# Two blocks of a graph network kernel joined: the last stage's odd tiles a step ahead, the edge copy moved on ScalarE, gathers without an index limit

## The edit

The last stage's code moves into functions that every engine calls at the end of its convolution code, so there is no block end between the stages. SyncE loads the odd tiles with a signal of their own (`o_lx`), the first four ahead of the end of the convolution. The odd tile of step i+1 is normalised, transposed, multiplied by W and copied with its bias in step i (`ahead`, on ScalarE), the first of them before the batch norm's coefficients exist; both node tiles of a step are then summed and stored together. In the convolution, ScalarE makes the edges' scaled copy `ms` (`edge_bias`) in the step of the matmul that it reads, and not one step later. The gathers have no index limit, and the target indices are clamped by a minimum on VectorE instead of copied; the scatters keep their limit. The pair of `h1n` loads of a step shares one semaphore.

```diff
@@ -295,15 +295,14 @@
         def place_indices(i, k):
 
             nc.vector.tensor_copy(get_idx[k][:, 0:J], src_t[:, cols(i, J)]).then_inc(a_gi, 1)
-            nc.vector.tensor_copy(get_idx[k][:, J:2 * J], dst_t[:, cols(i, J)]).then_inc(a_gi, 1)
+            nc.vector.tensor_scalar(get_idx[k][:, J:2 * J], dst_t[:, cols(i, J)], N - 1, None, ALU.min).then_inc(a_gi, 1)
 
         def gather_half(g, k, first):
 
             for j in range(first, first + J):
                 g.indirect_dma_start(
                     out=xg[k][:, j * D:(j + 1) * D], out_offset=None, in_=x[:, :],
-                    in_offset=bass.IndirectOffsetOnAxis(ap=get_idx[k][:, j:j + 1], axis=0),
-                    bounds_check=N - 1, oob_is_err=False).then_inc(a_get[k], 16)
+                    in_offset=bass.IndirectOffsetOnAxis(ap=get_idx[k][:, j:j + 1], axis=0)).then_inc(a_get[k], 16)
 
...
@@ -1076,7 +1075,7 @@
             return acte_loop[:, i * G:(i + 1) * G] if i < LOOP_END else acte_rest[i - LOOP_END][:, :]
 
         b_get, b_ld = sems("b_get", 4), sems("b_ld", 4)
-        b_h = sems("b_h", 4)
+        b_h = sems("b_h")
         b_gi = sem("b_gi")
         b_abs, b_tr, b_scan = (sem("b_" + n) for n in ("abs", "tr", "scan"))
         b_w = sem("b_w")
...
@@ -1093,6 +1092,240 @@
             return zn[k] if d == 0 else zm[k % 2]
 
         BS, BW, BD, BN, BE = bank[0:2], bank[2], bank[3:5], bank[5:7], bank[7]
...
+        o_ld, o_lx = sems("o_ld", 4), sems("o_lx", 4)
...
+        def last_gpsimd(g):
+            def scatter(i, k, h):
+                hold(g, o_pi, i + 1)
+                hold(g, o_sum[2], i + 1)
+
+                with g.If(late > 0):
+                    g.dma_start(block_rows(acte_d, i), hn[k][:, :]).then_inc(o_keep, 16)
+                    hold(g, o_keep, 16 * i + 16)
+                hold(g, o_st[k], 32 * h + 32)
+                for j in range(J):
+                    g.indirect_dma_start(
+                        out=out[:, :], in_=hn[k][:, j * D:(j + 1) * D],
+                        out_offset=bass.IndirectOffsetOnAxis(ap=put_idx[k][:, j:j + 1], axis=0),
+                        in_offset=None, bounds_check=N - 1, oob_is_err=False).then_inc(o_put[k], 16)
+            g.wait_ge(s_flag, 4)
+            late = g.value_load(any_late[0:1, 0:1])
+            steps(g, EG, scatter, 4, EG - LOOP_END)
+            for k in range(4):
+                g.wait_ge(o_put[k], 64 * ((EG + 3 - k) // 4))
+                g.wait_ge(o_st[k], 32 * ((EG + 3 - k) // 4))
+            late_rows(g, out, acte_d, D, hn[0], o_late, o_pi)
+
+        def last_sync(sp):
+            def odd_rows(i, k, h):
+                wait(sp, o_sum[1], i - 3)
+                sp.dma_start(ox[1][k], rows(x1_d, 2 * i + 1, D)).then_inc(o_lx[k], 16)
+
+            def step(i, k, h):
+                early = isinstance(i, int) and i < 4
+                if not early:
+                    odd_rows(i, k, h)
+                    wait(sp, o_sum[0], i - 3)
+                sp.dma_start(ox[0][k], rows(x1_d, 2 * i, D)).then_inc(o_ld[k], 16)
+                wait(sp, b_an[k], 16 * h + 16)
+                sp.dma_start(oa[k][:, :], block_rows(act_d, i)).then_inc(o_ld[k], 16)
+                wait(sp, o_sum[2], i - 3)
+                sp.dma_start(ox[2][k], block_rows(xe_d, i)).then_inc(o_ld[k], 16)
+            for i in range(4):
+                odd_rows(i, i, 0)
+            wait(sp, b_tr, EG)
+            wait(sp, b_wd, EG)
+            steps(sp, EG, step, 4, EG - LOOP_END)
+
+        def last_vector(dve):
+            def node_rows(i, k, h):
+
+                k2 = k % 2
+                v.tensor_copy(ln[k2][:, :], ln_t[:, cols(i, 3 * J)]).then_inc(o_ln, 1)
+                wait(dve, o_lx[k], 16 * h + 16)
+                if isinstance(i, int) and i < 2:
+                    wait(dve, b_ntr, 2 * EG)
+                wait(dve, o_t, i - 1)
+                wait(dve, o_ln, i + 1)
+                for j in range(J):
+                    row = slice(j * D, (j + 1) * D)
+                    last = v.tensor_scalar(hr[k2][:, row], ox[1][k][:, row], ln[k2][:, j:j + 1],
+                                           ln[k2][:, 2 * J + j:2 * J + j + 1], ALU.mult, ALU.add)
+                last.then_inc(o_r, 1)
+
+            def leaky(i, k, h):
+                wait(dve, o_u, i + 1)
+                v.scalar_tensor_tensor(out=ua[k % 2][:, :], in0=BM[:, :], scalar=biasc[:, :], in1=ua[k % 2][:, :],
+                                       op0=ALU.add, op1=ALU.max).then_inc(o_a, 1)
+
+            def add_rows(i, k, h, n):
+                if n < 2:
+                    if isinstance(i, int) and i < 4:
+                        wait(dve, b_an[k], 16 * ((EG + 3 - k) // 4))
+                    wait(dve, o_st[k], 32 * h)
+                else:
+                    wait(dve, o_put[k], 64 * h)
+                    v.tensor_copy(put_idx[k][:, :], put_t[:, cols(i, J)]).then_inc(o_pi, 1)
+                wait(dve, o_tr[n], i + 1)
+                wait(dve, o_ld[k], 48 * h + 48)
+                v.tensor_tensor(oo[n][k][:, :], BY[n][k % 2][:, :], ox[n][k], ALU.add).then_inc(o_sum[n], 1)
+            def step(i, k, h):
+                if there(back(-1, i, k, h)[0]):
+                    node_rows(*back(-1, i, k, h))
+                if there(i):
+                    leaky(i, k, h)
+                if there(back(1, i, k, h)[0]):
+                    for n in range(3):
+                        add_rows(*back(1, i, k, h), n)
+            node_rows(0, 0, 0)
+
+            c = {n: tile[:, :] for n, tile in small.items()}
...
+            chained(v.reciprocal(c["inv"], c["std"]))
+            chained(v.tensor_tensor(c["scale"], gammac[:, :], c["inv"], ALU.mult))
+            chained(v.tensor_tensor(c["prod"], c["mean"], c["scale"], ALU.mult))
+            v.tensor_tensor(c["shift"], betac[:, :], c["prod"], ALU.subtract).then_inc(o_coef, 1)
+            steps(dve, EG, step, 4, EG - LOOP_END)
+            step(EG, EG % 4, EG // 4)
+        def last_scalar(act):
+            def store(i, k, h, n):
+                wait(act, o_sum[n], i + 1)
+                if isinstance(i, int) and 2 * i + n == NG - 1:
+                    act.wait_ge(o_st[k], 32 * h + 16)
...
+            def ahead(i, k, h):
+                hidden(i, k, h)
+                biased(i, k, h)
+
+            def step(i, k, h):
+                if there(back(2, i, k, h)[0]):
+                    for n in range(2):
+                        store(*back(2, i, k, h), n)
+                if there(i):
+                    for n in (2, 0, 1):
+                        outputs(i, k, h, n)
+                if there(back(-1, i, k, h)[0]):
+                    ahead(*back(-1, i, k, h))
+            act.wait_ge(b_act, EG)
+            ahead(0, 0, 0)
+            act.wait_ge(o_chain, 12)
+            s.activation(small["std"][:, :], small["var"][:, :], ACT.Sqrt, bias=eps_col[:, :]).then_inc(o_std, 1)
+            act.wait_ge(o_coef, 1)
+            steps(act, EG, step, 4, EG - LOOP_END)
+            for i in range(EG, EG + 2):
+                step(i, i % 4, i // 4)
+            for k in range(4):
+                act.wait_ge(o_st[k], 32 * ((EG + 3 - k) // 4))
+
+        def last_tensor(pe):
...
+            def step(i, k, h):
+                if there(back(-1, i, k, h)[0]):
+                    forward(*back(-1, i, k, h))
+                if there(i):
+                    for n in (2, 0, 1):
+                        backward(i, k, h, n)
+                if there(back(-1, i, k, h)[0]):
+                    times_w(*back(-1, i, k, h))
+            pe.wait_ge(b_scan, EG)
+            forward(0, 0, 0)
+            times_w(0, 0, 0)
+            steps(pe, EG, step, 4, EG - LOOP_END)
 
         with nc.Block() as block:
             @block.gpsimd
...
+                            in_offset=bass.IndirectOffsetOnAxis(ap=get_idx[k][:, j:j + 1], axis=0))\
+                          .then_inc(b_get[k], 16)
                 steps(g, EG, step, 4, EG - LOOP_END)
+                last_gpsimd(g)
 
             @block.sync
             def _(sp):
@@ -1119,8 +1353,9 @@
                     for d in range(2):
                         k4 = 2 * (k % 2) + d
                         wait(sp, b_ntr, 2 * i + d - 3)
-                        sp.dma_start(h1n[k4][:, :], rows(h_d, 2 * i + d, D)).then_inc(b_h[k4], 16)
+                        sp.dma_start(h1n[k4][:, :], rows(h_d, 2 * i + d, D)).then_inc(b_h[k % 2], 16)
                 steps(sp, EG, step, 4, EG - LOOP_END)
+                last_sync(sp)
 
             @block.vector
             def _(dve):
...
@@ -1191,6 +1426,7 @@
                 steps(dve, EG, step, 4, EG - LOOP_END)
                 for i in range(EG, EG + 2):
                     step(i, i % 4, i // 4)
+                last_vector(dve)
 
             @block.scalar
             def _(act):
@@ -1213,13 +1449,12 @@
                         store_nodes(*back(3, i, k, h))
                     if there(i):
                         source_rows(i, k, h)
```

(157 more changed lines are left out.)

127 lines of the change are left out of this document (removed).

## What the kernel has to compute

```python
h = jnp.maximum(_layernorm(x, axis=-1), 0.0)
x = x + _L0_gnn_ref(h, edge_weight, src, dst, W1, b1, W2, b2, U1, c1, U2, c2)
h = jnp.maximum(_layernorm(x, axis=-1), 0.0)
x = x + _L1_gnn_ref(h, W, bias, gamma, beta, stack([src, dst]))

# L0: messages over the edges, maximum per target node, update of every node
msg = jax.nn.relu(concatenate([h[src], h[dst], w[:, None]], axis=1) @ W1 + b1) @ W2 + b2
agg = where(deg > 0, jax.ops.segment_max(msg, dst), 0)
return jax.nn.relu(concatenate([h, agg], axis=1) @ U1 + c1) @ U2 + c2

# L1: convolution with self loops, leaky relu, batch norm over all nodes
norm = dinv[src] * dinv[dst]                      # loops appended to src and dst
agg = jax.ops.segment_sum((x @ W)[src] * norm[:, None], dst) + bias
a = jnp.where(agg >= 0, agg, 0.01 * agg)
return (a - mean(a, 0)) * rsqrt(var(a, 0) + 1e-5) * gamma + beta
```

## The kernel as it stood

| | |
|---|---|
| time, median of 3 | 1465.4 us (1464.51 to 1467.6) |
| the profiled execution | 1462.79 us, span 1461.2 us |
| TensorE / VectorE / ScalarE / GpSimd busy | 76% / 75% / 61% / 67% |
| granted TensorE clock, mean | 0.938 |
| first stage, 130 to 840 us | DMA share 0.60, 192 GB/s |
| convolution, 840 to 1170 us | DMA share 0.87 up to 1140 us |
| last stage, 1180 to 1440 us | DMA share 0.93, 319 GB/s |

### Its profile

How to read it: one execution, slowest core, us unless ns; L and a number is a source line. 1 busy time by engine, 2 the same in 40 slices (tenths; PEclk the granted TensorE clock), 3 DMA queues, 4 the chain that set the end, 5 groups by cost and what they waited for, 6 DMA issues and landing times. The chain is left out here.

```text
span 1461.2 us, 25667 instructions
## 1 busy us (share of the span) xinstructions
PE 1110.9 (76%) x5216; PEld 682.7 (47%) x5216; DVE 1102.0 (75%) x2965; ACT 896.8 (61%) x1816; POOL 984.0 (67%) x992
## 2 busy tenths in 40 slices
PE   1299888888988888889879348898888746666660
PEld 0155444554554454545445235666556534444440
DVE  3578787887886877887788438888899978777771
ACT  0268767777776767777677425555555547676661
POOL 2756777777777777777776466665666217777775
PEclk9999989999999989999999769999999979999996
DMA  2447556566566566556565468888999579999992
GB/s 69 124 122 222 188 178 214 181 187 214 184 199 209 184 191 210 188 196 213 186 197 169 153 222 293 292 289 288 293 294 302 187 259 340 331 349 343 345 329 71
DMA packets 185034, 329.02 MB, mean 225 GB/s; under 512 B 34300, under 2 KB 38591, under 8 KB 184985
## 3 DMA queue, kind: packets, MB, share of 16 engines
q1 hardware_dynamic: 109107, 194.14, 40.2%
q10 hardware_dynamic: 44518, 77.85, 14.6%
q0 software_dynamic: 31360, 56.51, 14.0%
HBM read 194.09 MB, written 142.05 MB: 230 GB/s over the span
## 5 line engine op out<-in xcount | busy, mean ns | idle before, releaser
L303 POOL DMA_INDIRECT xg<-in_x,get_idx x392 | 395.4, 1009 | 156.6 <-issue 111.3
L1104 POOL DMA_INDIRECT xg<-h_d,get_idx x196 | 195.2, 996 | 115.8 <-issue 72.2
L1315 POOL DMA_INDIRECT out_x<-hn,put_idx x196 | 193.5, 987 | 110.2 <-DVE put_idx L1398 51.7
L687 POOL DMA_INDIRECT h_d<-he,put_idx x196 | 197.9, 1009 | 84.1 <-issue 52.4
L288 DVE BATCH_NORM_STATS2 st<-xg 128x6 f32<-128x256 f32 x196 | 69.7, 419 | 125.9 <-DMA xg<-in_x,get_idx 125.9
L932 ACT ACTIVATE hn<-xn,nb,rs 128x128 f32<-128x128 f32 x392 | 160.4, 483 | 1.1 <-DVE nb L842 1.1
L900 ACT ACTIVATE h1n<-x1n,rs 128x128 f32<-128x128 f32 x392 | 155.6, 481 | 1.7 <-DVE rs L771 1.7
L1227 ACT ACTIVATE hn<-bank,biasc_slope 128x512 f32<-128x512 f32 x98 | 67.4, 688 | 133.1 <-PE bank L1272 133.1
L994 PE MATMUL bank<-u,zn 128*128 128x128 f32 x784 | 123.5, 305 | 0.0
L994 PEld LDWEIGHTS bank<-u,zn 128*128 128x128 f32 x784 | 103.8, 206 | 23.9 <-issue 23.9
L1026 PE MATMUL bank<-tn,u1a 128*128 128x512 f32 x196 | 110.4, 647 | 0.9 <-ACT zn L944 0.9
(11 more groups left out here) (197 smaller groups left out, 2737.9 us busy)
## 6 DMA issues: line engine op xcount, KB each, us to landing
xn<-in_x SPq DMA_DIRECT2D x98, 256.0 KB, 3.0
x_d<-x1n SPq DMA_DIRECT2D x98, 256.0 KB
h_d<-h1n ACTq DMA_DIRECT2D x98, 256.0 KB, 2.1
h1n<-h_d SPq DMA_DIRECT2D x98, 256.0 KB, 4.2
xg<-x_d SPq DMA_DIRECT2D x98, 256.0 KB
keepb<-pen_d SPq DMA_DIRECT2D x49, 256.0 KB, 5.3
xe_d<-xe SPq DMA_DIRECT2D x49, 256.0 KB, 4.1
he_d<-he ACTq DMA_DIRECT2D x49, 256.0 KB, 2.4
```

What stands on the lines that cost most here:

```text
L303: g.indirect_dma_start(out=xg[k][:, j * D:(j + 1) * D], out_offset=None, in_=x[:, :], in_offset=bass.IndirectOffsetOnAxis(ap=get_idx[k][:, ...
L687: g.indirect_dma_start(out=h_d[:, :], in_=he[k][:, j * D:(j + 1) * D], out_offset=bass.IndirectOffsetOnAxis(ap=put_idx[k][:, j:j + 1], axi ...
L1104: g.indirect_dma_start(out=xg[k][:, j * D:(j + 1) * D], out_offset=None, in_=h_d[:, :], in_offset=bass.IndirectOffsetOnAxis(ap=get_idx[k][ ...
L1315: g.indirect_dma_start(out=out[:, :], in_=hn[k][:, j * D:(j + 1) * D], out_offset=bass.IndirectOffsetOnAxis(ap=put_idx[k][:, j:j + 1], axi ...
```

## Timing with the edit

Faster: a run takes 2.4% less time than it did.

| | before | after |
|---|---|---|
| time, median | 1465.4 us | 1429.6 us (1426.55 to 1433.61) |
| ratio, 95% interval | 1 | 0.9755 (0.9727 to 0.9783) |
| span of the profiled execution | 1461.2 us | 1429.0 us |

The kernel became 36 us faster. GpSimd issues every indirect copy of the kernel, so its rows cut the span into five stretches that can be set side by side. All numbers are distances between start times of indirect copies in the two traces, in us.

A forecast was written before the change was run, and what follows sets the result against it. It took GpSimd to bound the first and last stages, and TensorE, VectorE and DMA to be near their limits in the convolution. 12 (convolution) + 8 (joint) + 5 (gathers) = 25 us, so 1440 us, range 1415 to 1454.

The forecast's parts named there:

- Convolution: In the convolution, the edge copy a step ahead ends VectorE's wait: about 28 us in all, half taken, 12 us.
- Gathers: GpSimd-bound first stage: dropping the index limit saves 0.01 to 0.02 us for each of 392 gathers, 5 us.
- Joint: Before the last stage's first scatter: odd tile's store some 6 us sooner, 2 us from no block end and earlier loads.
- The last stage's pace: Last stage: the scatters keep their limit and pace (196 at 1.286 us, 252 us), so the joint's gain reaches the end.
- The strongest way to slower: Last stage: ScalarE's new order stretches the step from 5.14 to 5.8 us, 32 us, near 1472 us; slower 0.08.

## Looking back

### Why the time came out below the forecast, and where the forecast erred

The main cause of the gain is the move of one ScalarE instruction in the convolution. The edge copy ms, taken a step earlier, ended VectorE's wait for it (24.6 us in 260 us of the stage before, none after), and the convolution's gathers ran from first to last in 269.4 us and not 300.6. With that copy alone put back the kernel took 1461.3 us against 1429.6, and those gathers took 299.3 us.

The forecast was 1440 us, by 12 us from the convolution, 8 at the joint and 5 from the gathers. The direction and the place of each gain were right, the terms were not, and one loss was left out:

- **Convolution: 12 us forecast, 31 measured.** The forecast named the right wait and priced it at 28 us, then halved it because TensorE, VectorE and DMA were near 90% busy. (Its 12 us is half of the 24.6 read in 260 us; half of 28 is 14.) That halving was the error. The 10% that were free are 30 us of a 300 us stage, as much as the wait was worth. After the change VectorE is busy for 100.00 of 100 us, TensorE for 98.55, and the DMA share is 0.97; the step is 5.6 us where it had alternated between 5.6 and 6.6 to 7.2 us. A busy share of 0.9 that comes from every engine waiting for the same late instruction isn't a limit. Perfetto Trace Analysis, a page of the Trainium skill, says in "Identifying the Most-Contended Engine" that for VectorE occupancy is a fair measure of how close one is to the roofline; the trace agrees here, as VectorE's 0.90 became 1.00 and the stage shortened by 10%.

- **Gathers: 5 us forecast, 14 measured.** The forecast took 0.01 to 0.02 us for the limit; it is 0.05 (mean 1.009 us with it, 0.956 without, 1.007 with the limit put back). The stage was read rightly in the main: GpSimd issued back to back, and the convolution began 14.0 us earlier. With the limit put back alone it began 13.5 us later again, and the kernel took 1447.7 us. Not all of the saving arrived: GpSimd spent 20.5 us less on the gathers of x (395.4 to 374.9), and stood idle 7.6 us longer ahead of the first stage's gathers and scatters, so it binds that stage for most of its length and not for all of it. Only the first stage gained: the convolution's gathers became as much cheaper, and its length stayed at 270 us with either. The same page of the Trainium skill says, in "DMA Instruction — SWDGE (GPSIMD)", that the profiled time of such an instruction ends when the last DSP has generated its descriptors and not when the data has moved; in the runs here that profiled time is what the limit changes (956 ns without it, 1007 with it put back).

- **Joint: 8 us forecast, 4.3 measured.** Six of the eight were to come from storing the even and the odd tile together, since the first scatter waited for the odd tile's store. That reading holds for the kernel before, although the trace names VectorE's `put_idx` as the releaser: the first scatter's own index copy had run at 1189.23 us and its rows were summed by 1190 us, so the store issued at 1193.16 us was what was left. The two tiles are stored together (1142.82 and 1143.20 us), but late. VectorE stood 3.92 us ahead of their sums for the next odd tile's ms, whose product ran at a low clock (0.53 from 1129 to 1138 us). The sums were ready by 1141 us, and the stores stand in ScalarE's queue behind the three outputs, the next relu and the wait for TensorE. With the old order in the joined block the first scatter came 47.6 us behind the last gather, with the new one 47.5: the order gained nothing. With the convolution's edge copy alone put back it came 50.5 us behind (47.0 to 47.7 in the four kernels that have the copy moved), so about 3 of the 4.3 us come from that copy too. Some 1.3 us are left to the joined block and the early loads; no run tells these two apart.

- **The last stage's pace: taken as unchanged, 17 us lost.** The forecast said that the scatters would keep their pace, so that whatever the joint gained would reach the end. They took 269.2 us and not 251.9. The new order puts the product with W behind all three outputs, and ScalarE, which takes its instructions in order, waits 1.22 us for it in each step. The step grew from 4.48 to 5.08 us at full clock. Four scatters take 5.14 us. Three steps in four still fitted, the fourth took 5.49, and the mean of 5.18 left nothing over; by estimate that alone is some 2 us in 49 steps. The rest came with the clock: 16 steps took 6.1 to 6.7 us, at a mean clock of 0.73 to 0.84, together 19.6 us above the pace. Before, steps of 4.48 made up for such a one; now it is a lasting loss for GpSimd. The strongest way to slower that the forecast gave was this very mechanism at 5.8 us a step and 32 us; it came to 5.49 us (269.2 / 49) and 17 us. Two runs show it. With the old order in the joined block the scatters took 251.4 us and the kernel 1413.6; with the new order kept and only the product moved between the outputs, 252.1 us and 1413.0. The rival, that TensorE's clock or a fuller DMA slows the stage whatever the order, falls: with the old order behind the same denser convolution the clock fell too (0.92 from 1200 to 1380 us, where the slower kernel had 0.89 and the kernel before 0.94) and DMA was as full (0.96, 0.94 and 0.99), and the scatters held their pace. How much of the clock's fall is itself the new order's doing, no run separates.

The errors were of opposite sign: the three gains came to 49.5 us in the traces, where the forecast had 25, and the loss of 17.2 us in the last stage was not counted. That the time came out within 11 us of the forecast is partly luck: with the product moved and that loss gone the kernel took 1413.0 us, 27 us below the forecast.

### What to carry to other kernels

Price a wait that recurs on a nearly full engine at its whole length, up to what the fullest engine has free: 0.90 busy in a stage of 300 us leaves 30 us. When an engine paces a stage, compare the mean step of each other engine with that pace, the loop's turn included. A chain that at full clock comes out at the pace (5.18 us to 5.14 here) has nothing to catch up with, and every disturbed step is lost. When work is taken a step ahead, look at what the in-order engine has to compute while the other engine answers: leave one independent instruction between the request and the use.

### What the runs showed of the hardware

An index limit on an indirect copy of 128 rows costs 0.05 us of GpSimd's 1.01 us, in both gather loops (1009 to 956 ns and 996 to 943 ns). The 0.30 us between two of them stay as they are, so back-to-back gathers of x start every 1.25 us and not every 1.30. In a stretch where 77 such copies fill 100 us (400 to 500 us of the kernel before), GpSimd reads as 77% busy and TensorE as 87%, and yet it is GpSimd that binds: 77 times 1.00 and 0.30 us are the 100 us, and with cheaper gathers 80 copies started in them. The gaps of 0.30 us, which the trace puts down to "issue", are part of its work.
